# Two sets of one-hot tiles and accumulators, and other steps of picking, in a five-layer graph network kernel

**Profile.** How to read it: one execution, slowest core, us unless ns; L and a number is a source line. 1 busy time by engine, 2 the same in 40 slices (tenths; PEclk the granted TensorE clock), 3 DMA queues, 4 the chain that set the end, 5 groups by cost and what they waited for, 6 DMA issues and landing times.

```text
span 9468.5 us, 135492 instructions
## 1 busy us (share of the span) xinstructions
PE 6181.2 (65%) x27112; PEld 4499.4 (48%) x27113; DVE 3125.9 (33%) x6858; ACT 1308.8 (14%) x2823; POOL 7054.8 (75%) x7475
## 2 busy tenths in 40 slices
PE   3777777766666666666666655666666656666665
PEld 3444444466566666434344434555555533333333
DVE  3333333334444444222222223333333322223332
ACT  1111111111111111000000002222222200000000
POOL 6777777677777777777777777777777757777777
PEclk7888888777777777788887875555555577777777
DMA  4111111133333333111111112222322211111111
GB/s 90 35 35 36 36 36 36 34 97 96 95 95 95 95 96 95 32 32 32 33 32 33 32 32 72 81 82 81 83 81 83 81 33 31 31 31 31 31 31 29
DMA packets 485434, 532.91 MB, mean 56 GB/s; under 512 B 247051, under 2 KB 314191, under 8 KB 484519
## 3 DMA queue, kind: packets, MB, share of 16 engines
q0 software_dynamic: 239072, 345.26, 16.3%
q1 hardware_dynamic: 106686, 91.54, 3.5%
q10 hardware_dynamic: 138825, 87.36, 3.2%
HBM read 446.20 MB, written 77.32 MB: 55 GB/s over the span
## 4 chain that ended last, share of the span: by engine, by line
POOL 69%; issue 23%; PE 4%; ACTq 2%; ACT 1%; DVE 1%; another core or an unknown queue 1%; DMA 0%; SPq 0%; POOLq 0%; DVEq 0%
POOL G L623 69%; PE PAG L1491 1%; PE PH L1491 1%; ACTq L479 1%; ACTq L487 1%; SPq L522 0%; PE NA L1491 0%; ACT G L889 0%; PE NB L1491 0%; DVE G L1288 0%; DMA G<-h_tab,SRC 0%; ACT STG L784 0%; DMA rel_tab<-STG 0%; ACT Y L767 0%
## 5 line engine op out<-in xcount | busy, mean ns | idle before, releaser
L1491 PE MATMUL PAG<-OH,G 128*64 128x96 f32 (+2 forms) x11964 | 1985.1, 346 | 2307.7 <-ACT G L889 501.6
L1491 PEld LDWEIGHTS PAG<-OH,G 128*64 128x64 f32 (+2 forms) x11964 | 1802.0, 225 | 2637.7 <-issue 2098.3
L623 POOL DMA_INDIRECT G<-far_tab,SRC x1527 | 1440.8, 944 | 485.2 <-issue 465.5
L623 POOL DMA_INDIRECT G<-h_tab,SRC x1524 | 1439.2, 944 | 479.4 <-issue 463.8
L623 POOL DMA_INDIRECT G<-rel_tab,IDX x1469 | 1386.2, 944 | 499.7 <-issue 448.1
L623 POOL DMA_INDIRECT G<-in_x,SRC x1482 | 1400.6, 945 | 473.7 <-issue 450.9
L623 POOL DMA_INDIRECT G<-x_tab,SRC x1469 | 1387.8, 945 | 465.5 <-issue 448.1
L1076 DVE TENSOR_TENSOR AGG<-AGG,PAG 64x96 f32 (+2 forms) x980 | 244.9, 250 | 4233.8 <-PE PAG L1491 4212.7
L1491 PE MATMUL PH<-HT 128*128 128x128 f32 (+2 forms) x4254 | 1165.2, 441 | 60.4 <-DVE HT L1114 46.7
L1491 PE MATMUL PH<-X,G 125*128 125x512 f32 (+1 forms) x1976 | 1138.2, 716 | 20.0 <-DVE G L1359 20.0
L1491 PE MATMUL PAG<-OH,HT 128*128 128x96 f32 (+1 forms) x3212 | 635.0, 376 | 582.2 <-ACT HT L882 578.6
(11 more groups left out here) (197 smaller groups left out, 4464.8 us busy)
## 6 DMA issues: line engine op xcount, KB each, us to landing
GROWS<-x_tab SPq DMA_DIRECT2D x4096, 0.2 KB
GROWS<-rel_tab SPq DMA_DIRECT2D x4096, 0.2 KB
GROWS<-in_x SPq DMA_DIRECT2D x3584, 0.2 KB
GROWS<-h_tab SPq DMA_DIRECT2D x3456, 0.5 KB
rel_tab<-STG ACTq DMA_DIRECT2D x200, 250.0 KB
GROWS<-far_tab SPq DMA_DIRECT2D x3072, 0.5 KB
GROWS<-x_tab ACTq DMA_DIRECT2D x3072, 0.2 KB
GROWS<-rel_tab ACTq DMA_DIRECT2D x3072, 0.2 KB
```

The costliest lines, as they stand in the source:

```text
L623: pool.indirect_dma_start(out=slot_of(p, h)[:, j, 0:tabs[p].shape[1]], out_offset=None, in_=tabs[p], in_offset=bass.IndirectOffsetOnAxis(a ...
L1491: return nc.tensor.matmul(dst, lhsT, rhs, start=start, stop=stop, skip_group_check=True)
```

**Old kernel.**

| | us |
|---|---|
| median of 3 runs (9467.32 to 9473.98) | 9469.83 |
| the profiled execution's own time | 9470.48 |
| its span, first to last instruction | 9468.5 |

**Reference program.**

```python
aggr = segment_sum(x[src], dst); h = x + aggr; x = ln(x + elu(h @ W1 + b1) @ W2 + b2)         # layer 0
m = relu(concat(x[src], x[dst], edge) @ mW1 + mb1) @ mW2 + mb2                                # layer 1
x = ln(x + relu(concat(x, segment_sum(m, dst)) @ uW1 + ub1) @ uW2 + ub2)
h = l2norm(mean(x[src], dst) @ Wl1 + b1 + x @ Wr1); h = relu(batch_norm(h))                   # layer 2
x = ln(x + l2norm(l2norm(mean(h[src], dst) @ Wl2 + b2 + h @ Wr2) + x))                        # layer 3
x = ln(x + segment_sum(x[src] @ weight[etypes], dst))                                         # layer 4
```

**Patch.** The picks get two sets of one-hot tiles and two accumulators. In layer 0 the second set takes the place of tables that are used up by then; in layers 2 and 4 it lies in `STG`. `DACC` becomes both halves of `PH1`, and `DTURN` moves to `NA`. A pick may begin while the former one is still being folded: PE waits for the fold of the pick before that, and DVE builds the one-hot one super before PE begins. Picks begin every 3rd super in layer 0 and every 2nd in layers 2 and 4: 57, 94 and 94. In layer 4 the turn, the product and the use of a picked chunk stand one super later than before. On SP the load of `X0` waits until the load of X has landed.

```diff
-DENSE_STEP = {0: 4, 2: 5, 4: 5}
-DENSE_LAYERS = sorted(DENSE_STEP)
-DENSE_LEAD = {p: step + (3 if p == 4 else 1) for p, step in DENSE_STEP.items()}
-DENSE_USES = {p: range(SHARED + 1 if p == 0 else DENSE_LEAD[p], SUPERS - 1, step) for p, step in DENSE_STEP.items()}
+DENSE_AFTER = {0: 1, 2: 1, 4: 4}
+DENSE_STARTS = {0: (22, (3,)), 2: (4, (2,)), 4: (1, (2,))}
+DENSE_LAYERS = sorted(DENSE_STARTS)
+
+
+def dense_starts(p, first, steps):
+
+    starts = [first]
+    for step in itertools.cycle(steps):
+        if starts[-1] + step + DENSE_AFTER[p] >= SUPERS - 1:
+            return starts
+        starts.append(starts[-1] + step)
+
+
+DENSE_STARTS = {p: dense_starts(p, *how) for p, how in DENSE_STARTS.items()}
+DENSE_USES = {p: [a + DENSE_AFTER[p] for a in starts[1:]] for p, starts in DENSE_STARTS.items()}
...
+def dense_at(p, s, later=0, end=False):
+
+    if p not in DENSE_LAYERS:
+        return None
+    starts = DENSE_STARTS[p][1:] if end else DENSE_STARTS[p][:-1]
+    return starts.index(s - later) if s - later in starts else None
...
-        HOTS0 = HT[0:HALF, o:o + 2 * SUPER].rearrange("p (h j c) -> p h j c", h=SLOTS, c=P)
+        hots0 = [HT[0:HALF, at:at + DENSE_PARTS * P].rearrange("p (j c) -> p j c", c=P) for at in (0, o)]
...
+        hots2 = [[G[0:HALF, h, HOT_SLOT:HOT_SLOT + min(HOT_SLOT, DENSE_PARTS - HOT_SLOT * h), :] for h in range(SLOTS)],
+                 [STG[0:HALF, 1, :].rearrange("p (j c) -> p j c", c=P),
+                  STG[0:HALF, 0, 2 * H:2 * H + (DENSE_PARTS - GROUP) * P].rearrange("p (j c) -> p j c", c=P)]]
+        HOT_TILES = [[[hots] for hots in hots0], hots2]
...
-        DACC = PH[1][:, 0:DENSE_BLOCKS * D]
-        DTURN = PH[0][0:D, 0:P]
+        DACC = [PH[1][:, k * 512:k * 512 + DENSE_BLOCKS * D] for k in range(2)]
+        DTURN = NA[0:D, 0:P]
...
                 sp.wait_ge(rows_out, ROWS_OUT)
+                sp.wait_ge(x_loaded, 16)
                 sp.dma_start(X0, x.rearrange("(a p) c -> p a c", p=HALF)).then_inc(dense_in, 16)
...
-                i = dense_begin(p, s)
+                i = dense_at(p, s, -1)
                 if i is not None and i + 2 < len(DENSE_USES[p]):
                     dense_rows_in(p, i + 2)
-                if p == 4:
-                    i = dense_begin(p, s - DENSE_STEP[p] - 1)
+                i = dense_at(p, s, 2, end=True)
                 if p == 4 and i is not None:
                     act.wait_ge(dense_turned, i + 1)
                     copy(DXT, DTURN).then_inc(dense_copied, 1)
...
-                i = dense_begin(p, s - DENSE_STEP[p])
+                i = dense_at(p, s, end=True)
                 if i is not None:
                     dense_pick(p, i)
-                i = dense_begin(p, s - DENSE_STEP[p] - 2)
+                i = dense_at(p, s, 3, end=True)
                 if p == 4 and i is not None:
                     dense_message(i)
-                i = dense_begin(p, s)
+                i = dense_at(p, s, -1)
                 if i is not None:
                     dense_one_hot(p, i)
...
                     if k == 0:
                         pe.wait_ge(dense_hot, n + 1)
-                        pe.wait_ge(dense_row, n)
+                        if n > 1:
+                            pe.wait_ge(dense_row, n - 1)
...
             def dense_stage(p, s):
...
-                i = dense_begin(p, s - DENSE_STEP[p])
-                if p == 4 and i is not None:
-                    pe.wait_ge(dense_row, dense_count(p, i) + 1)
-                    pe.wait_ge(dense_msg, i)
-                    mm(DTURN, dense_rows(p, dense_count(p, i)), IDENT[:, :]).then_inc(dense_turned, 1)
-                i = dense_begin(p, s - DENSE_STEP[p] - 1)
+                i = dense_at(p, s, 2, end=True)
                 if p == 4 and i is not None:
                     pe.wait_ge(dense_copied, i + 1)
+                    pe.wait_ge(dense_msg, i)
                     for k in range(2):
                         c = slice(k * 512, k * 512 + 512)
                         last = mm(DMAPS[:, c], DXT, wrel[:, c])
                     last.then_inc(dense_mapped, 1)
-                for k in range(DENSE_STEP[p]):
-                    i = dense_begin(p, s - k)
-                    if i is not None:
-                        dense_parts(p, i, dense_parts_of(p, k))
+                i = dense_at(p, s, 1, end=True)
+                if p == 4 and i is not None:
+                    pe.wait_ge(dense_row, dense_count(p, i) + 1)
+                    mm(DTURN, dense_rows(p, dense_count(p, i)), IDENT[:, :]).then_inc(dense_turned, 1)
+                if p in DENSE_LAYERS:
+                    dense_parts(p, *dense_parts_of(p, s))
```

More of the change, by code:

```diff
@@ L19 @@
+import itertools
 from contextlib import ExitStack
@@ L100 @@
 ACT_SUPERS = [range(49 if p == 0 else n + 1, SUPERS - 1, n) for p, n in enumerate(ACT_STEPS)]
-DENSE_STEP = {0: 4, 2: 5, 4: 5}
-DENSE_LAYERS = sorted(DENSE_STEP)
-DENSE_LEAD = {p: step + (3 if p == 4 else 1) for p, step in DENSE_STEP.items()}
-DENSE_USES = {p: range(SHARED + 1 if p == 0 else DENSE_LEAD[p], SUPERS - 1, step) for p, step in DENSE_STEP.items()}
+DENSE_AFTER = {0: 1, 2: 1, 4: 4}
[9 more added lines that the diff above has]
+DENSE_USES = {p: [a + DENSE_AFTER[p] for a in starts[1:]] for p, starts in DENSE_STARTS.items()}
 DENSE_SUPERS = sorted(set().union(*DENSE_USES.values()))
 DENSE = len(DENSE_SUPERS)
+assert DENSE <= P and min(DENSE_USES[0]) > SHARED
 DENSE_CHUNK = GROUP - 2
@@ L113, with dense_parts_of @@
 HOT_SLOT = GROUP // 2
[L116 to L125, removed]
+def dense_at(p, s, later=0, end=False):
[3 more added lines that the diff above has]
+    return starts.index(s - later) if s - later in starts else None
+def dense_parts_of(p, s):
+    starts = DENSE_STARTS[p]
+    for i in range(len(starts) - 1):
+        if starts[i] <= s < starts[i + 1]:
+            k, n = s - starts[i], starts[i + 1] - starts[i]
+            return i, range(-(-DENSE_PARTS * k // n), -(-DENSE_PARTS * (k + 1) // n))
+    return None, ()
 def gnn_kernel(nc, x, xT, src_c, src_e, dst_c, dst_r, type_c, type_e, src_d, src_dc, type_dc, efT, W1, b1, W2, b2, mW1, mb1, mW2T, mb2,
@@ L461, in dense_column, with dense_hots @@
             return DENSE_SUPERS.index(DENSE_USES[p][i])
-        def dense_hots(p):
-            return HOTS2 if p else HOTS0
+        def dense_hots(p, n):
+            return HOT_TILES[0 if p == 0 else 1][n % 2]
         def dense_v(p, n):
@@ L1342, in dense_pick @@
                 n = dense_count(p, i)
+                at = dense_column(p, i)
+                acc = DACC[n % 2]
                 dve.wait_ge(dense_summed, n + 1)
-                nc.vector.scalar_tensor_tensor(halves(DACC), IOTA[:, 0:DENSE_BLOCKS].unsqueeze(2)
-                                               .to_broadcast([P, DENSE_BLOCKS, D]), BLOCK8[:, dense_column(p, i):dense_column(p, i) + 1], halves(DACC),
+                nc.vector.scalar_tensor_tensor(halves(acc), IOTA[:, 0:DENSE_BLOCKS].unsqueeze(2)
+                                               .to_broadcast([P, DENSE_BLOCKS, D]), BLOCK8[:, at:at + 1], halves(acc),
                                                ALU.is_equal, ALU.mult).then_inc(dense_masked, 1)
@@ L1348, in dense_pick @@
                 dve.wait_ge(dense_masked, masked[0])
[L1349 to L1350 removed]
+                nc.vector.tensor_reduce(dense_rows(p, n), acc.rearrange("p (j c) -> p c j", c=D), AX.X, ALU.add)                  .then_inc(dense_row, 1)
             def dense_one_hot(p, i):
@@ L1355, in dense_one_hot @@
                 dve.wait_ge(v_in[n % V_BUFS], 16 * (n // V_BUFS + 1))
[L1356 to L1360, removed]
+                lo = 0
+                for hots in dense_hots(p, n):
+                    shape = [HALF, hots.shape[1], P]
+                    last = nc.vector.scalar_tensor_tensor(hots, dense_v(p, n).unsqueeze(1).to_broadcast(shape),
                                                           PIOTA[0:HALF, 0:1],
-                                                          PART_P[:, lo:hi].unsqueeze(2).to_broadcast(shape),
+                                                          PART_P[:, lo:lo + shape[1]].unsqueeze(2).to_broadcast(shape),
                                                           ALU.subtract, ALU.is_equal)
+                    lo += shape[1]
+                assert lo == DENSE_PARTS
                 last.then_inc(dense_hot, 1)
@@ L1607, in dense_parts @@
             def dense_parts(p, i, parts):
+                if i is None:
+                    return
                 n = dense_count(p, i)
+                tiles = [hots[:, k, :] for hots in dense_hots(p, n) for k in range(hots.shape[1])]
                 if p == 0 and i == 0:
@@ L1614, in dense_parts @@
                         pe.wait_ge(dense_hot, n + 1)
-                        pe.wait_ge(dense_row, n)
+                        if n > 1:
+                            pe.wait_ge(dense_row, n - 1)
```

(2 more changed lines are left out.)

5 lines of the change are left out of this document (removed).

**Effect.** New time over old: 0.9826, so faster.

| | before | after |
|---|---|---|
| median, us | 9470.0 | 9304.74 (9304.24 to 9309.12) |
| profiled execution, us | 9470.48 | 9309.12 |
| its span, us | 9468.5 | 9307.2 |

The medians are of four executions each. The ratio is 0.9826, 95% interval 0.9809 to 0.9843: 165 us less. The forecast was 9303.

The account below looks back on a forecast made before the run. POOL, with its gathers, was taken to set the pace of every layer. From the profiled 9470.5 us, 157.4 for gathers and 10.3 for X0 after X were subtracted: 9302.8, stated as 9303, range 9285 to 9360.

Parts of the forecast that it names:

- Gathers that fall away: POOL, layers 0, 2 and 4: each further pick saves one gather, 157.4 us in all while POOL stays the bound.
- X0 after X: Layer 0: with X0 held back, X lands near 88 us, not 116, and POOL's wait for PE goes: 10.3 us gained.
- rival (c): Layer 0, super 12: X0 loaded behind X holds ACT up, 46 us lost, 9359 us at most; chance 0.04.
- The seam before layer 4: POOL's one wait in layer 4, for the table at the seam of two layers: 51.5 us before the change.
- PE's need: Layers 2 and 4: at the upper clock PE needs 8.9 and about 8.7 us per super, against POOL's 9.0.
- (a): Layer 4: PE alone becomes the bound at 9.3 us per super, 56 us given back, 9359 us; chance 0.13.
- (b): Layers 2 and 4: clock stays, PE is the bound at 10.5 and 11.4 us per super, 10036 us; chance 0.06.
- DVE and ACT for nothing: Layers 2 and 4: DVE's and ACT's added work for picks fits within 9.0 us per super, costing nothing.
- (d): More DVE one-hots hold up POOL's gathers: 126 x 2.5 = 315 us, 9618 us, slower; chance 0.02.

Follow-up runs that it names:

- both experiments: Changed kernel without SP's wait for X before loading X0: 9317.48 us; kernel before with that wait alone: 9461.02 us.

**Why the prediction was right.**

The forecast was 9303 and the median 9304.74. Term by term, on the profiled executions (9470.5 to 9309.1, 161.4 us, where the sum said 167.7):

- **Gathers that fall away (157.4).** Right. The counts and the 1.249 us hold: POOL's busy time fell by 119.5 us and its issue by 39.5 (2276.4 to 2236.9), 159.0 together. With the old steps the gain is gone (9465).
- **X0 after X (10.3).** The mechanism is right (both experiments). The landing was put at 88 us and came near 91, since X went at 302 packets per us and not 310. The pause of 10.59 us went, but POOL's waits for PE fell by 8.7 in all (21.3 to 12.6), because small ones came in: 1.6 us less than the term. X0, put at 128 us and 310 packets per us, went at 260 (9375 packets of q1 from 92 to 128 us) and was in near 140; ACT asked for it at 146.8, so rival (c) was missed by some 7 us, less than the prediction allowed for.
- **The seam before layer 4.** The sum held it fixed. It went from 51.5 us to 56.5. With the 1.6 above that is 6.6 us, nearly the 6.3 by which the sum was off; the 1.6 that the gathers gave beyond their term and smaller pieces at the ends of the span and the other seams make up the rest. The seam stands between 50.1 and 56.5 us in the kernels run here, for instance 53.2 with the one-hots doubled and 50.6 with 84 picks in layer 0; what sets it was not looked for.
- **PE's need.** This term carried the prediction, and its direction is right: with parts in its waits PE runs at 0.97 and 0.98, as the earlier trace rows said, and POOL stays the bound. Its size was too high: 8.9 and 8.7 us per super against 7.7 and 8.1 measured. In layer 2 I had left all but the parts at the old mean clock, and a further part costs 0.86 us in a row (two records), not the 0.95 of three parts with their modelled end. So the margin was 0.9 to 1.3 us per super and not 0.1 to 0.3; by that, rivals (a) and (b) were further off than their chances of 0.13 and 0.06 said.
- **DVE and ACT for nothing.** Right. PE's waits for one-hots (20.0 us in the earlier trace rows) are 0.0 in layer 2, and DVE could take 200 us more in each layer. By the rule of the Trainium skill beside (d) (SBUF — State Buffer, section "SBUF: two separate sides") the time would be that of (d) only if the one-hots run in a two-port mode; the prediction took that for given, and no row shows it.
- **Two sets.** The prediction gave them no price of their own. With one set the same picks would have cost 285 us, mostly in layer 2; that this part decides the sign there is what the prediction didn't say.

The mechanism is right: POOL set the pace before and after, and the time fell with its gathers. That the median came within 2 us of the forecast is luck: the four executions span 5 us, and the seam alone moved by 5.

**What to carry to other kernels.**

An engine that feeds the bound needs a margin measured with added work, not read off its busy share: here 90% busy was 1.3 us of room in 9.0, and 98.5% was still no bound. When work is moved to TensorE, cost it at the clock of the stretch that it will create, and look for waits that are left inside that stretch: behind the seventeen of 2.1 to 2.7 us here, work ran slowly more often than not. Before steps are made denser, list for each single tile of the chain who must be done with it by then: the one `DMAPS` cost 43 us of POOL's time, and with one step of DVE moved they were gone.

**What the runs showed of the hardware.**

- PE held a granted clock of 1.00 through 1700 us of work without a gap, with fp32 matmuls only. Equal waits did not always end alike: of seventeen waits of 2.08 to 2.66 us in layer 4 of the kernel with six picks in eleven supers, six were followed by a product of 3.6 to 3.75 us (one read at a clock of 0.50) and nine by one of 1.95.
- The same indirect gather took 944 to 945 ns on average in some profiled executions and 946 to 947 in others. For some 7300 gathers on the path that is some 15 us. The kernel before took 9470 us in one series and 9488 in another, without a trace of the latter; in that series, too, single executions stood lower (9470.24 of it, 9306.60 of the kernel with the one-hots doubled, which has 944 to 945 ns). That is more than some of the effects measured here, and ratios of medians within one series are what takes most of it out.
